# A two-layer graph network: the residual's product moved into the second edge pass, the last pair cut to one tile, VectorE's loop at another address

**Profiler page.** The page is one execution under the profiler, slowest core; times in us unless marked ns, Lnnn a source line. Parts: engine busy times, 40 slices in busy tenths (PEclk is TensorE's granted clock), DMA queues, the critical chain, the costliest instruction groups (busy, mean ns, idle before and its releaser), DMA issues. The chain is left out here.

```text
span 6676.8 us, 108759 instructions
## 1 busy us (share of the span) xinstructions
PE 5326.5 (80%) x22641; PEld 4073.6 (61%) x22641; DVE 3194.5 (48%) x10797; ACT 2690.9 (40%) x7088; POOL 3670.5 (55%) x4192
## 2 busy tenths in 40 slices
PE   3477777765666659867999999999896799999999
PEld 2244444443444448735676677666674688888888
DVE  8832222211111124466777777666664444444443
ACT  3433333332332322213555555555554244444443
POOL 2377777777777733257777777777773111111110
PEclk6688888888887879979999999999998899999999
DMA  6444444455555533375555555555554211111110
GB/s 141 144 123 124 126 125 124 126 133 138 138 138 138 137 95 106 90 228 137 148 149 146 146 145 145 139 139 139 138 140 78 81 31 31 31 31 29 31 31 6
DMA packets 489451, 744.67 MB, mean 112 GB/s; under 512 B 117334, under 2 KB 372046, under 8 KB 488105
## 3 DMA queue, kind: packets, MB, share of 16 engines
q0 software_dynamic: 171232, 467.42, 26.0%
q1 hardware_dynamic: 310570, 266.73, 16.6%
q10 hardware_dynamic: 7200, 6.56, 0.3%
HBM read 593.23 MB, written 147.19 MB: 111 GB/s over the span
## 5 line engine op out<-in xcount | busy, mean ns | idle before, releaser
L1017 POOL DMA_INDIRECT reg<-t_xn,sidx x1632 | 1545.6, 947 | 516.4 <-issue 473.1
L1208 PE MATMUL psB<-reg 128*128 128x257 f32 x4896 | 1550.1, 411 | 349.9 <-DMA reg<-t_hs,sidx 289.7
L1017 POOL DMA_INDIRECT reg<-t_hs,sidx x1632 | 1548.4, 949 | 502.9 <-issue 477.3
L1208 PEld LDWEIGHTS psB<-reg 128*128 128x128 f32 x4896 | 898.6, 200 | 641.9 <-issue 288.2
L1467 PE MATMUL psA<-reg,fold 128*128 128x257 f32 x3264 | 1010.0, 391 | 133.0 <-DVE nb L2528 122.8
L2194 DVE TENSOR_TENSOR reg<-psT,slot_c 128x1024 f32<-128x1024 f32 x204 | 249.8, 1224 | 1581.0 <-PE psB L1208 1580.6
L2528 DVE SCALAR_TENSOR_TENSOR nb<-psA,reg 128x257 f32<-128x257 f32 x1632 | 666.2, 421 | 502.1 <-DMA reg<-t_xn,sidx 254.7
L1926 ACT COPY reg<-psB 128x257 f32<-128x257 f32 x1630 | 604.1, 371 | 743.5 <-PE psB L1208 713.7
L1208 PE MATMUL psA<-reg 128*128 128x257 f32 x1632 | 567.5, 466 | 395.0 <-DMA reg<-t_hs,sidx 382.5
L1467 PEld LDWEIGHTS psA<-reg,fold 128*128 128x128 f32 x3264 | 592.5, 191 | 326.1 <-DVE nb L2528 224.3
L1666 PE MATMUL psB<-reg 128*128 128x256 f32 x3200 | 732.0, 380 | 2.2 <-ACT reg L1996 2.2
(11 more groups left out here) (440 smaller groups left out, 6676.5 us busy)
## 6 DMA issues: line engine op xcount, KB each, us to landing
t_sum<-reg SPq DMA_DIRECT2D x408, 128.5 KB
reg<-t_qk SPq DMA_DIRECT2D x1632, 16.1 KB
reg<-t_hs,sidx POOLq DMA_INDIRECT x1632
reg<-t_xn,sidx POOLq DMA_INDIRECT x1632
nb<-in_x SPq DMA_DIRECT2D x100, 128.0 KB
nb<-t_xnT SPq DMA_DIRECT2D x100, 128.0 KB
nb<-t_xn2T SPq DMA_DIRECT2D x100, 128.0 KB
t_sum<-zrow SPq DMA_DIRECT2D x5, 1285.0 KB
```

The lines of the kernel that those rows point to most:

```text
L1017: nc.gpsimd.indirect_dma_start(out=GR[:, slot, 0:D], out_offset=None, in_=table_[:, :], in_offset=bass.IndirectOffsetOnAxis(ap=sidx[:, h, ...
L1208: return mm(psums[:, 0:D1], SEL[:, s, :], GR[:, ring_slot, :], start=True, stop=True)
```

**Timings so far.**

- median of three runs: 6680.97 us (6676.18 to 6682.86)
- profiled execution: its own time: 6678.57 us
- profiled execution: its span: 6676.8 us
- busy: PE, DVE, ACT, POOL: 5326.5, 3194.5, 2690.9, 3670.5 us
- mean granted TensorE clock: 0.912
- second edge pass, about: 3085 to 5130 us of the span
- final phase, about: 5190 us to the end

**Computes.**

```python
# first layer: feed-forward over chosen tokens
h = gelu(sel @ w1 + b1)
y = h @ w2 + b2
# second layer, edges: attention over incoming edges
scores = sum(q[dst] * k[src]) * scale + (edge_weight[:, None] @ we + be)[:, 0]
attn = exp(scores - segment_max(scores)[dst]) / segment_sum(...)[dst]
out = segment_sum(v[src] * attn[:, None], dst)
x = layer_norm(x + out + linear(x, ws, bs), g1, b1)      # linear(x, ws, bs): "the residual's product"
x = layer_norm(x + linear(gelu(linear(x, w_ff1, b_ff1)), w_ff2, b_ff2), g2, b2)
# second layer, linear attention beside it
q, k, v = split(rmsnorm(x, g_pre) @ w_qkv)
# second layer, 8 experts, all of them for every token
h = relu(bn(h @ W1[e])); h = relu(bn(h @ W2[e])); y = sum_e(w[e] * (h @ Wo[e] + bo[e]))
```

**Modification.** The product of the normalized tiles with `w_s` leaves the final phase. It is made in the first half of the second edge pass, from the transposed tile that is already there for `w_qkv`, at chunk 11 of each 16; VectorE adds the bias at chunk 14, and the tile is stored in a new table `t_self`, which the final phase loads in the place of the transposed tile. The load of the next transposed tile is issued after that store. In the last pair of the token feed-forward and of the final phase, the products and activations cover one tile instead of two. VectorE's fourth phase has six groups written out ahead of its loop instead of one, which moves the code behind it, the loops of the second edge pass among it. The small one-time steps between the two halves of the pass stand at other chunks.

```diff
@@ -832,23 +836,24 @@
                         return
-                    if not end:
-                        need(sp, "C1", "mm_b", t + 1)
-                        sp.nop(nofuse=True)
-                        sp.dma_start(turn_xT[j], t_xn2T[tile_rows(t + TRIO), :]).then_inc(xT_in[j], 16)
                     need(sp, "C1", "ev_b", t + 1)
...
                 else:
-                    t = u - 2
+                    t, j = u - 2, (j + 2) % TRIO
                     if isinstance(t, int) and t < 0:
...
                     sp.nop(nofuse=True)
-                    sp.dma_start(t_q[tile_rows(t), :], turn_q[(j + 2) % TRIO]).then_inc(q_st[(j + 2) % TRIO], 16)
+                    sp.dma_start(t_q[tile_rows(t), :], turn_q[j]).then_inc(q_st[j], 16)
+                    need(sp, "C1", "self_ok", t + 1)
+                    sp.nop(nofuse=True)
+                    sp.dma_start(t_self[tile_rows(t), :], turn_self[j]).then_inc(self_st[j], 16)
+                    if not end:
+                        sp.dma_start(turn_xT[j], t_xn2T[tile_rows(t + TRIO), :]).then_inc(xT_in[j], 16)
             def keys_end(it, h):
-                keys(it, h, True)
+                keys(it, h, h > 0)
@@ -893,6 +898,7 @@
                 sp.wait_ge(q_st[j], 16 * (NA if j > 0 else NA - 1))
+                sp.wait_ge(self_st[j], 16 * (NA if j > 0 else NA - 1))
             carry_rows(2)
@@ -905,7 +911,7 @@
                     sp.dma_start(nbuf(s, 769, HID), t_q[tile_rows(t), :]).then_inc(ld[s], 16)
-                    sp.dma_start(nbuf(s, 1024, D), t_xn2T[tile_rows(t), :]).then_inc(ld[s], 16)
+                    sp.dma_start(nbuf(s, 1024, D), t_self[tile_rows(t), :]).then_inc(ld[s], 16)
@@ -1382,14 +1388,14 @@
-            def hidden(g):
+            def hidden(g, n=P2):
                 need(pe, "P3", "tT_sb", 2 * g + 2)
...
                         for k in range(KD):
-                            last = mm(psB[b // 2][:, (b % 2) * 512 + (m % 2) * P2:(b % 2) * 512 + (m % 2 + 1) * P2],
-                                      s_w1[:, k, m * P:(m + 1) * P], v_T[:, k, :],
+                            at = (b % 2) * 512 + (m % 2) * P2
+                            last = mm(psB[b // 2][:, at:at + n], s_w1[:, k, m * P:(m + 1) * P], v_T[:, k, 0:n],
                                       start=(k == 0), stop=(k == KD - 1))
@@ -1404,11 +1410,12 @@
             def body(g, last=False):
-                hidden(g)
-                forward(g, 0)
+                hidden(g, P if last else P2)
+                done = forward(g, 0)
                 if not last:
                     flip_tokens(g + 1)
-                forward(g, 1).then_inc(sg["mm_b"], 2)
+                    done = forward(g, 1)
+                done.then_inc(sg["mm_b"], 2)
             flip_tokens(0)
@@ -1495,20 +1502,27 @@
                 u, j = TRIO * it + cc // 16, cc // 16
-                if cc % 16 != 3 or isinstance(u, int) and u < 1:
+                if isinstance(u, int) and u < 1:
                     return
-                pe.wait_ge(xT_in[j], xT_base[j] + 16 * it + (0 if j == 0 else 16))
-                need(pe, "C1", "q_max", u - 1)
-                for k in range(KD):
-                    last = mm(psT[1][:, 0:3 * HID], turn_xT[j][:, k * P:(k + 1) * P], w_qkv[:, k, :],
-                              start=(k == 0), stop=(k == KD - 1))
-                last.then_inc(sg["mm_b"], 1)
+                if cc % 16 == 3:
+                    pe.wait_ge(xT_in[j], xT_base[j] + 16 * it + (0 if j == 0 else 16))
+                    need(pe, "C1", "self_ok", u - 1)
+                    for k in range(KD):
+                        last = mm(psT[1][:, 0:3 * HID], turn_xT[j][:, k * P:(k + 1) * P], w_qkv[:, k, :],
+                                  start=(k == 0), stop=(k == KD - 1))
+                    last.then_inc(sg["mm_b"], 1)
+                if cc % 16 == 11:
+                    need(pe, "C1", "q_max", u)
+                    for k in range(KD):
+                        last = mm(psT[1][:, 0:D], turn_xT[j][:, k * P:(k + 1) * P], w_s[:, k, :],
+                                  start=(k == 0), stop=(k == KD - 1))
+                    last.then_inc(sg["self_ps"], 1)
...
                 keys(it, cc)
-                if cc == 43:
+                if cc == 47:
                     need(pe, "C1", "hs_ok", NT)
-                    need(pe, "C1", "q_max", NT)
+                    need(pe, "C1", "self_ok", NT)
                     tr(psT[1][:, 0:P], kmax[:, :], ident[:, :]).then_inc(pe_one, 1)
@@ -1588,15 +1602,16 @@
+            def tiles_of(p):
+                return 1 if isinstance(p, int) and p == NG - 1 else 2
+
             def residual_and_mix(p):
...
                 need(pe, "P6", "var2_ok", 2 * p)
-                for s in range(2):
-                    for k in range(KD):
-                        mm(psRM[s][:, 0:D], nbuf(s, 1024 + k * P, P), w_s[:, k, :], start=(k == 0), stop=False)
+                for s in range(tiles_of(p)):
                     for k in range(KD):
                         mm(psRM[s][:, 0:D], nbuf(s, 1280 + k * P, P), w_v[:, k, :],
-                           start=False, stop=(k == KD - 1))
+                           start=(k == 0), stop=(k == KD - 1))
                     last = mm(psRM[s][:, D:2 * D], nbuf(s, 1536, P), w_m2[:, :], start=True, stop=True)
@@ -1660,16 +1676,17 @@
-            def wide_layer(ps, weights, e, x, done):
+            def wide_layer(g, ps, weights, e, x, done):
+                n = P * tiles_of(g)
                 for m in range(KD):
                     for k in range(KD):
-                        last = mm(ps[:, m * P2:(m + 1) * P2], weights[:, e, k, m * P:(m + 1) * P], x[:, k, :],
+                        last = mm(ps[:, m * P2:m * P2 + n], weights[:, e, k, m * P:(m + 1) * P], x[:, k, 0:n],
                                   start=(k == 0), stop=(k == KD - 1))
...
                 wait(pe, l1_sb, g * EX + e)
-                wide_layer(ps1, g_w1, e, y_T, l1_ps)
+                wide_layer(g, ps1, g_w1, e, y_T, l1_ps)
@@ -1699,12 +1716,12 @@
                         pe.wait_ge(l2_sb, n + 1)
-                        for s in range(2):
+                        for s in range(tiles_of(g)):
                             wait(pe, lo_ok, n * 2 + s - 1)
...
                                           start=(k == 0), stop=(k == KD - 1))
-                            last.then_inc(lo_ps, 1)
+                            last.then_inc(lo_ps, 2 // tiles_of(g))
                 if finish:
@@ -1991,9 +2008,10 @@
                 act.wait_ge(ready, g * EX + e + 1)
+                n = P if isinstance(g, int) and g == NG - 1 else P2
                 for m in range(KD):
                     j = e * KD + m
-                    last = fn(to[:, m, :], ps[:, m * P2:(m + 1) * P2], ACT.Relu,
+                    last = fn(to[:, m, 0:n], ps[:, m * P2:m * P2 + n], ACT.Relu,
                               bias=moe[:, i + 1, j:j + 1], scale=moe[:, i, j:j + 1])
@@ -2499,7 +2517,7 @@
             tokens(0)
-            ch.groups(NG - 1, body)
+            ch.groups(NG - 1, body, peel=6)
             body(NG - 1, True)
@@ -2592,21 +2610,16 @@
                        ALU.mult).then_inc(sg["res_ok"], 1)
+                if cc % 16 == 14:
+                    need(v, "C1", "self_ps", t + 1)
+                    wait(v, self_st[j], 16 * (it if j > 0 else it - 1))
+                    tt(turn_self[j], psT[1][:, 0:D], row("bs"), ALU.add).then_inc(sg["self_ok"], 1)
...
                 keys(it, cc)
-
-            def keys_end(it, cc):
-                keys(it, cc)
-                if cc == 46:
-                    v.wait_ge(pe_one, 4)
-                    link(red(small[:, 2:3], psT[1][:, 0:P], AX.X, ALU.max))
-                    link(red(small[:, 5:6], col("mem_k", 0, MEM), AX.X, ALU.max))
-                    signal(tt(small[:, 2:3], small[:, 2:3], small[:, 5:6], ALU.max))
-                    signal(ts(small[:, 3:4], small[:, 2:3], -1.0, None, ALU.mult))
@@ -2616,10 +2629,16 @@
             def contexts_begin(it, cc):
-                if cc == 3:
+                if cc == 1:
+                    v.wait_ge(pe_one, 4)
+                    link(red(small[:, 2:3], psT[1][:, 0:P], AX.X, ALU.max))
+                    link(red(small[:, 5:6], col("mem_k", 0, MEM), AX.X, ALU.max))
+                    signal(tt(small[:, 2:3], small[:, 2:3], small[:, 5:6], ALU.max))
+                    signal(ts(small[:, 3:4], small[:, 2:3], -1.0, None, ALU.mult))
+                if cc == 6:
                     v.wait_ge(pe_one, 5)
                     signal(nc.vector.tensor_copy(kneg[:, :], psT[1][:, P:2 * P]))
-                if cc == 8:
+                if cc == 14:
                     v.wait_ge(pe_one, 6)
@@ -2638,7 +2657,7 @@
             ch.groups(NA - 1, lambda it: body(it, keys), peel=1, start=1)
-            body(NA - 1, keys_end)
+            body(NA - 1, keys)
             body(NA, contexts_begin)
@@ -2702,7 +2723,7 @@
                     sums_complete(v, "P6", 2 * p + s)
```

(33 more changed lines are left out.)

**Effect.** Run time stayed within half a per cent, down by 0.38%.

The changed kernel takes 6656.82 us (median of six runs, 6649.94 to 6663.82), against 6680.27 us for the kernel before in the same runs. The ratio is 0.9962, with a 95% interval of 0.9951 to 0.9972: 23 us less, where 6630 us, some 50 us less, was forecast. The profiled executions span 6676.8 and 6662.1 us, 14.7 us apart; the one of the changed kernel was the longest of its six, 7 us above their median.

A forecast was written before the change was run, and what follows sets the result against it. It took TensorE as the final phase's limit and GpSimd as nearly the limit in the second edge pass: 6681 - 74 + 25, about 6632 us. It predicted 6630 us, range 6600 to 6660, with 0.9 for faster.

The forecast's parts named there:

- The gross gain of 74 us: Final phase and token feed-forward: TensorE is the limit; 46 us from the product's removal and 28 us from the last pair.
- The product's removal: Final phase: eight matmuls of 0.229 us fewer per pair, 1.83 us, about 46 us over 25 pairs, all on the path.
- The halved last pair: Final phase and token feed-forward: dropped output matmuls 7 us, half-width expert matmuls 12 us, the rest some 9; together 28 us.
- About half is hidden: Second edge pass: GpSimd nearly the limit, TensorE waits 1.9 us per tile against 0.92 added; 25 of 46 us charged.
- Another address gets nothing net: VectorE's loop in the second edge pass: a new address may change its 38.4 us of standstill, but GpSimd hardly waits; 0 net.
- The rival that it named: Second edge pass: full 46 us paid, moved VectorE loop stalls at more places, 80 us; about 6733 us; slower given 0.04.

**Why the prediction was right in its direction and wrong in the price of the second edge pass.**

**The main cause.** The change took about 69 us out of the node phases and gave 49 us back in the first half of the second edge pass. There the residual's product on TensorE came on top of turns that were already longer than GpSimd's pace of 60 us per 48 gathers, because VectorE stood still for some 3 us at the head of each turn of its loop (48 gathers) and TensorE stood with it. With the product the turns lasted 64.8 us instead of 61.4. The products are about 40 of the 49 us, and TensorE's clock, which fell at the head of seven turns instead of one, is about 10. Either half of this cause can be taken away. With the product left out of this half, the kernel took 6614 us and the pass 2063 us; with the same products issued in the second half, 6611 us and 2050 us, as before the change (both kernels 0.9904 of the kernel before). With the product in place and VectorE's loop moved to another address by 48 added memsets (52 instructions nearer to the program's beginning than in the changed kernel) the kernel took 6613 us (0.9891), the pass 2051 us, and the stall was 0.44 us. The changed kernel stands at 0.9962.

**The gross gain of 74 us: right, 69 us measured.** The step took TensorE as the limit of the final phase and priced its matmuls at 0.229 us each. The product's removal was priced at 1.83 us per pair, 46 us in all; the period of a pair fell from 57.64 to 55.92 us, 1.72 us, which over 25 pairs is 43 us. The halved last pair, with the token feed-forward, was priced at 28 us. Of the 68.7 us measured in these stretches, that leaves 26 us. The gain comes off the path whole, as TensorE is 987 of 1000 us busy there before and after.

**"About half is hidden", 25 us for the product in the pass: wrong, the pass grew by 49 us.** The step divided TensorE's waits in a stretch by its tiles, found 1.9 us per tile beside 0.92 us of new work, and took the waits as room. But they stood in single pieces at other chunks: one of about 2.2 us at the head of a turn, where VectorE stands still, and in each tile one of 0.3 us for VectorE and one of 0.9 us where ScalarE evicts late behind VectorE's long block. The product is issued at another chunk, where TensorE had no idle time. By the starts of the scores, the four chunks around it took 5.85 us instead of 4.99 (in the first tile of a turn instead of 4.99 to 5.20), so nearly all of the product's 0.86 us (four matmuls of 0.215 us) is paid in every tile: nothing was hidden within a turn, and TensorE was idle for 98 us of the first half before and 96 us after. Nor did GpSimd's pace hide it. The turns of 61.4 us were already above 60.0, so GpSimd's small total of waits (16.7 us in 700) said that it was near the limit, not that it was the limit; after the change these waits were 60.7 us. The same products cost nothing in the second half of the pass, where VectorE waits for gathered rows (166 us in 700) and the turns last 60.0 us with or without them. The step also put the clock at nothing.

**"Another address gets nothing net": wrong for this kernel.** Moving VectorE's loop alone changed nothing in the kernel before (0.9997), which is the step's reason in small. But with the product in the pass the same move is worth 0.7%: with the loop left at its old place the changed kernel took 6697 us, slower than the kernel before (1.0032), with VectorE standing still for 5.8 us per turn and turns of 68.3 us. The forecast's range of 6600 to 6660 us held the result only because the change carried its own repair, and that was luck: no step of the forecast preferred one place to another. The rival that it named, a moved loop that stalls in more places, happened in kind in the kernel with the old place: 2.8 us more of stall per turn, in 13 turns and not in 34, and some 40 us in all and not 80.

**What the stall is.** The profile shows an idle VectorE that waits for no semaphore, right behind the loop's branch. It depends on the code ahead of the loop: with 48 one-column memsets put there in the kernel with the old place, and nothing else changed, it went from 5.8 to 0.44 us. Counted in VectorE's compiled instructions, it was 3.3 us and then 1.2 us more with the loop at number 1,197; 5.8 us at 1,204; about 3.0 us at 1,304; 0.44 us at 1,252. The second piece came 10 records behind the branch in the first case and 3 records behind it in the second, with the loop 7 instructions later, as if a fixed place in the program was being passed. Fetching instructions in blocks would look like this, but no run shows the fetch itself. The Trainium skill, "Runtime: NRT & Kernel Launch", section "Instruction fetch mechanics", says that a taken branch whose target is no longer held forces a fetch before execution goes on; the traces agree in kind. The rule by which one place costs next to nothing was not measured. The Trainium skill, "Advanced Engine Details and Errata", section "Control Flow Timing", puts a compare-and-branch at about 108 ns. In this loop the trace records the branch at 60 ns, and behind it 0.22 us until VectorE's next record in the kernel with the memsets and 2.7 to 3.5 us in the others: here the cost of a turn's end is the stall behind the branch and not the branch. The loop of the second half of the pass does not stall: in all kernels it goes on 0.23 to 0.27 us behind its branch. It has 271 records a turn where the one that stalls has 336 (330 before the change). Whether the length makes the difference was not tested.

**The clock.** In the changed kernel the turns last either about 63.9 or about 65.5 us. The difference lies in the first chunks. Each time TensorE has waited about 2.2 us for VectorE; in one turn its matmuls then run at the full clock of 2.4 GHz, in another at 1.2 GHz. The changed kernel's TensorE timeline, both kinds, and the windows of the two stretches (the granted clock is the third column from the end):

```profile
3281.68 0.70 PE L1214 MATMUL psB<-reg 128*128 128x257 f32 x2
...
3346.38 1.22 PE L1214 MATMUL psB<-reg 128*128 128x257 f32 x2
```
```profile
3280.70:3283.20 2.50, 2.50 (x12) 1.77 (x13) 2.50 (x7) 0.67 (x2) 1.89 (x2) 1.00 0.41 111
3344.70:3347.90 3.20, 3.20 (x9) 1.79 (x10) 2.45 (x6) 0.26 (x1) 2.40 (x3) 0.52 0.33 74
```

The slow kind costs 1.6 us (6.47 instead of 4.88 us for the first four chunks). Of the 13 turns with a stall, the head was slow in 7 in the changed kernel, in 1 in the kernel before, in 2 with the new place alone, in 7 without the product, in 1 with the products in the other half, and in all 13 with the loop at its old place, where TensorE waits 4.3 to 5.2 us each time. With the stall gone, none of these turns has a slow head (about 5.0 us each). So of the 3.4 us by which a turn grew on average, about 2.5 us are the three products, and about 0.9 us is this clock. Why it fell after some waits of 2.2 us and not after others stays open, and so does whether the product had a part in it.

**What stays open.** No run had both no product in the first half and no stall, so how far below 61.5 us such turns would go was not seen. The split of the halved last pair into its parts was read from the traces only.

**What to carry to other kernels.**

An engine's idle time in a stretch is room for new work only at the place where the work is put; look where the waits stand in a turn, and compare the turn's length with the pace of the engine that is thought to be the limit, before anything is called hidden. If two halves of a pass have different limits, put the work beside the half that waits for something else: here that would be worth some 40 us, estimated from the kernels at 0.9962 and 0.9904 of the one before (6657 and 6611 us, in two sets of runs; in the second nothing reads the products). A long loop with an idle piece at its head that nothing releases deserves a try at another address, with real instructions as the shift, and any change of code ahead of it moves it again.

**What the hardware showed that was not expected.**

- VectorE's idle time at the head of a turn of a long loop was 5.8, 3.0 or 0.44 us, with nothing changed but the code ahead of the loop. In the changed kernel that is 6697, 6657 and 6613 us, each from its own set of runs (1.0032, 0.9962 and 0.9891 of the kernel before).
- The loop of the second half of the same pass, 271 records a turn instead of 336, had no such idle time in any kernel: it went on 0.23 to 0.27 us behind its branch.
- A wait of 2.2 us of TensorE was followed by a granted clock of 0.52 in some turns and not in others; the fall cost 1.6 us each time. After waits of 4.3 to 5.2 us it was at the lower level in all 13 turns.
- `nop` lines without a wait left no instruction in VectorE's program, so they shift nothing.
